# Sixteen output projections moved in among the gate and up products, the second norm in the last attention slots, and Wq and Wo kept in bf16 in DRAM

### What is the reference?

```python
# h = layernorm(x);  x: (4, 4096, 2048) f32
q = rmsnorm((h @ Wq).reshape(b, s, 16, 128)); k = rmsnorm((h @ Wk).reshape(b, s, 4, 128))
v = (h @ Wv).reshape(b, s, 4, 128)
attn = softmax(causal(q @ k.T * 128 ** -0.5))
x = x + (attn @ v) @ Wo + h
y = layernorm(x)
g = silu(y @ fp8(gate_w) * gate_scale)        # gate_w, up_w: (2048, 6144)
u = (y @ fp8(up_w)) * up_scale
x = x + ((g * u) @ fp8(down_w)) * down_scale  # down_w: (6144, 2048)
```

### Which lines change?

The feed-forward loses its program block of its own and follows in the same one. The last 16 output pieces run one after the first half of each of the first 16 gate and up slices. The second norm works in half rows of 1,024 columns, applied by VectorE and no longer by ScalarE: 12 half rows of the first 1,024 tokens as fillers of slots 30 and 31, 4 after slot 31, 16 among slices 8 to 11 and 17 to 20. The normalized rows are transposed into four buffers `yT` instead of `y2T`. Wq and Wo are stored in bf16 in DRAM (`wqd`, `wod`) during the first pass over each and read from there afterwards. The down stage has six buffers for loads (`oc`) and four for results (`ot`) where four served for both, and the whole scale row is loaded once.

```diff
 def q_no(g):
@@ -81,12 +86,40 @@
     return 2 * g if g < 2 else fill_base(g - 2)
...
+FF0 = fill_base(NSLOT) + 4
...
     return fill_base(g) + 2 * has_q(g) + w % 2
+def tp_no(k):
+    if k < 12:
+        return fill_base(30 + k // 6) + 2 + k % 6
+    if k < 16:
+        return fill_base(NSLOT) + k - 12
+    if k < 24:
+        return FF0 + 9 + (k - 16) // 2 + (k - 16)
+    return FF0 + 24 + k - 24
+def tp_slice(k):
+    j = (k - 16) // 2
+    return 8 + j if j < 4 else 13 + j
+def apply_step(k):
+    if k < 12:
+        return 30 + k // 6, fill_end(30 + k // 6, 2 + k % 6) - 3
+    return 31, 24 + k - 12
 
...
@@ -546,36 +581,47 @@
...
-    qraw = sb("qraw", 1024, F32, 166 * KB)
-    qsq = sb("qsq", 1024, BF16, 170 * KB)
-    qr = sb("qr", 1024, F32, 172 * KB)
+    qraw = sb("qraw", 1024, F32, 160 * KB)
+    qsq = sb("qsq", 1024, BF16, 164 * KB)
+    qr = sb("qr", 1024, F32, 168 * KB)
+    qh = [sb(f"qh{i}", 1024, BF16, at_kb * KB) for i, at_kb in enumerate((172, 174, 166))]
...
-    wot = [sb(f"wot{i}", 8 * 512, BF16, (144 + 8 * i) * KB) for i in range(2)]
-    yrow = [sb(f"yrow{i}", D, F32, (96 + 8 * i) * KB) for i in range(2)]
-    yn = [sb(f"yn{i}", D, BF16, (186 + 4 * i) * KB) for i in range(2)]
-    y2T = sb("y2T", DC * TOK, BF16, 0)
+    yrow = [sb(f"yrow{i}", 1024, F32, (186 + 4 * i) * KB) for i in range(2)]
+    yn = [sb(f"yn{i}", 1024, BF16, (194 + 2 * i) * KB) for i in range(4)]
+    yT = [sb(f"yT{i}", DC * 512, BF16, at_kb * KB) for i, at_kb in enumerate((80, 96, 64, 144))]
     gbuf = [sb(f"gbuf{i}", DC * 256, U8, (160 + 8 * i) * KB) for i in range(2)]
     ubuf = [sb(f"ubuf{i}", DC * 256, U8, (164 + 8 * i) * KB) for i in range(2)]
+    fuse_lo = sb("fuse_lo", 32 * 1024, BF16, 0)
+    fuse_hi = sb("fuse_hi", 16 * 1024, BF16, 112 * KB)
+    gact = [sb(f"gact{i}", 512, BF16, (198 + i) * KB) for i in range(2)]
+    dbuf = [sb(f"dbuf{i}", 8 * 512, U8, (186 + 4 * i) * KB) for i in range(3)]
+    dsB = sb("dsB", D, F32, 80 * KB)
+    oc = [sb(f"oc{i}", 512, F32, (88 + 2 * i) * KB) for i in range(6)]
+    ot = [sb(f"ot{i}", 512, F32, (100 + 2 * i) * KB) for i in range(4)]
+    GB = bank[0:2]
+    UB = bank[2:4]
+    def fuse(i):
+        return fuse_lo[:, i * 1024:(i + 1) * 1024] if i < 32 else fuse_hi[:, (i - 32) * 1024:(i - 31) * 1024]
...
@@ -611,6 +664,13 @@
                 sp.wait_ge(d_fill, wo_no(w) + 1)
                 sp.dma_start(out=x1d[ob * 128:(ob + 1) * 128, cb * 512:(cb + 1) * 512], in_=pc[p][:, :]).then_inc(x1_out[p], 16)
...
+            for g in range(8):
+                if g in (2, 3):
+                    sp.wait_ge(wq4_in[g - 2], 16)
+                    sp.dma_start(out=wqd[g], in_=wq_slice(g)[:, :]).then_inc(wq4_out, 16)
+                else:
+                    sp.wait_ge(wq_in[g % 2], 16 if g < 2 else 16 * (g // 2))
+                    sp.dma_start(out=wqd[g], in_=wq_slice(g)[:, :]).then_inc(wq_out[g % 2], 16)
...
                 sp.dma_start(out=pc[p][:, :], in_=x[r * 128:(r + 1) * 128, cb * 512:(cb + 1) * 512]).then_inc(pc_in[p], 16)
+                if w < 16 and w % 4 == 1:
+                    for h in range(2):
+                        sp.wait_ge(wo_in[h], 16 * (w // 4 + 1))
+                        sp.dma_start(out=wod[w // 4, h], in_=wos[h][:, :]).then_inc(wo_out[h], 16)
...
+            def final(y):
+                ob, fc = out_at(y)
+                sp.wait_ge(d_out, y + 1)
+                sp.dma_start(out=out[ob * 128:(ob + 1) * 128, fc * 512:(fc + 1) * 512], in_=ot[y % 4][:, :]).then_inc(out_done[y % 4], 16)
...
+            sp.wait_ge(t_u, 2 * NICG)
+            sp.dma_start(out=dsB[:, :], in_=dsc.broadcast_to([128, D])).then_inc(ds_in, 16)
+            for y in range(64):
+                ob, fc = out_at(y)
+                if y >= 6:
+                    sp.wait_ge(d_out, y - 5)
+                sp.dma_start(out=oc[y % 6][:, :], in_=x1d[ob * 128:(ob + 1) * 128, fc * 512:(fc + 1) * 512]).then_inc(oc_in[y % 6], 16)
+                if y >= 4:
+                    final(y - 4)
+            for y in range(60, 64):
+                final(y)
...
                 else:
                     pool.wait_ge(t_fill, q_no(g - 4) + 2)
                 c = g % 8
-                pool.dma_start(out=wq_slice(g)[:, :],
-                               in_=wq[:, c * 256:(c + 1) * 256].rearrange("(dc p) f -> p dc f", p=128)).then_inc(wq_in[g % 2], 16)
+                if g < 10:
+                    pool.wait_ge(wq_out[g % 2], 16 * (g // 2 - 1))
+                if g < 8:
+                    pool.dma_start(out=wq_slice(g)[:, :],
+                                   in_=wq[:, c * 256:(c + 1) * 256].rearrange("(dc p) f -> p dc f", p=128)).then_inc(wq_in[g % 2], 16)
+                else:
+                    if g == 8:
+                        pool.wait_ge(wq4_out, 32)
+                        pool.wait_ge(wq_out[0], 48)
+                        pool.wait_ge(wq_out[1], 48)
+                    pool.dma_start(out=wq_slice(g)[:, :], in_=wqd[c]).then_inc(wq_in[g % 2], 16)
 
...
-                sems, _ = wo_count(cb)
-                if 0 < cb < 13:
+                if cb:
                     pool.wait_ge(t_fill, wo_no(4 * cb - 1) + 1)
...
-                    pool.dma_start(out=wo_bufs(cb)[h][:, :],
-                                   in_=wo[h * 1024:(h + 1) * 1024, c * 512:(c + 1) * 512].rearrange("(hd p) f -> p hd f", p=128)
-                                   ).then_inc(sems[h], 16)
+                    if cb < 4:
+                        if cb:
+                            pool.wait_ge(wo_out[h], 16 * cb)
+                        pool.dma_start(out=wos[h][:, :],
+                                       in_=wo[h * 1024:(h + 1) * 1024, c * 512:(c + 1) * 512].rearrange("(hd p) f -> p hd f", p=128)
+                                       ).then_inc(wo_in[h], 16)
+                    else:
+                        if cb == 4:
+                            pool.wait_ge(wo_out[h], 64)
+                        pool.dma_start(out=wos[h][:, :], in_=wod[c, h]).then_inc(wo_in[h], 16)
 
             def residual(w):
                 ob, cb, p = piece(w)
...
@@ -665,6 +758,32 @@
                 pool.wait_ge(pc_in[p], 16 * (w // 3 + 1))
                 pool.tensor_scalar(pc[p][:, :], pc[p][:, :], ra[:, r:r + 1], rb[:, r:r + 1],
                                    ALU.mult, ALU.subtract).then_inc(p_res, 1)
+            def gate_up(hf, ich):
+                c = hf * ICH + ich
...
             load_wq(4)
@@ -677,22 +796,28 @@
                     residual(2 * g - 15)
                     if g % 2:
                         load_wo((g - 7) // 2)
-            load_wo(13)
-            for w in range(48, 56):
-                residual(w)
-            load_wo(14)
-            pool.wait_ge(a_ring, sum_entry(31) + 1)
-            pool.wait_ge(d_qh, NSLOT)
-            for i in range(2):
-                cols = slice(i * 256, (i + 1) * 256)
-                pool.dma_start(out=gbuf[i].bitcast(FP8)[:, :],
-                               in_=gw[:, cols].rearrange("(dc p) f -> p dc f", p=128)).then_inc(gu_in[i], 16)
-                pool.dma_start(out=ubuf[i].bitcast(FP8)[:, :],
-                               in_=uw[:, cols].rearrange("(dc p) f -> p dc f", p=128)).then_inc(gu_in[i], 16)
-            load_wo(15)
-            for w in range(56, 64):
-                residual(w)
+                if g == 30:
+                    pool.wait_ge(d_qh, NSLOT)
+                    pool.wait_ge(t_ring, score_entry(29, 31) + 1)
+                    gate_up(0, 0)
+            pool.wait_ge(t_ring, score_entry(31, 31) + 1)
+            gate_up(0, 1)
+            for hf in range(2):
+                for ich in range(2, ICH):
+                    if hf == 0 and ich < 18:
+                        residual(46 + ich)
+                        if ich in (5, 9, 13):
+                            load_wo(12 + (ich - 1) // 4)
+                    gate_up(hf, ich)
+                    if ich >= ICH - 3:
+                        down(hf, ich - (ICH - 3))
+                for n in range(3, 24):
+                    down(hf, n)
+                    if hf == 0 and n in (12, 16):
+                        gate_up(1, (n - 12) // 4)
 
         @blk.tensor
         def _(pe):
...
                 chunk, k = divmod(w, 16)
...
+                        mm.then_inc(t_fill, 1)
+                    yield
+            def transposed(k):
+                f = tp_no(k)
+                pe.wait_ge(d_fill, f - 1)
+                pe.wait_ge(d_apply2, k + 1)
+                src = yn[k % 4] if k < 16 else yn[k % 2]
+                for c in range(8):
+                    mm = pe.transpose(psF[f % 2].bitcast(BF16)[:, c * 128:(c + 1) * 128], src[:, c * 128:(c + 1) * 128], ident[:, :])
+                    if c == 7:
...
@@ -743,6 +879,9 @@
                 if g >= 8:
                     yield from output(2 * g - 16)
                     yield from output(2 * g - 15)
+                if g >= 30:
+                    for k in range(6 * (g - 30), 6 * (g - 29)):
```

(198 more changed lines are left out.)

288 lines of the change are left out of this document (46 added, 242 removed).

### What does the profiler show before the change?

One profiled execution on the slowest core, in us unless ns is written; L12 is line 12 of the kernel. 1 busy time (PEld: TensorE's weight loads), 2 busy tenths in 40 slices (PEclk: granted clock), 3 DMA queues, 4 the chain that ended last, 5 costly groups with the idle time before them and its releaser, 6 DMA issues.

```text
span 3596.5 us, 43735 instructions; the slowest of 8 cores (3551.2 to 3596.5 us)
## 1 busy us (share of the span) xinstructions
PE 3283.4 (91%) x15558; PEld 1505.3 (42%) x15808; DVE 1076.5 (30%) x1755; ACT 1044.8 (29%) x1223; POOL 367.2 (10%) x286
## 2 busy tenths in 40 slices
PE   5998788899999976299999999999999999999998
PEld 3443344444444432144444444444444444444443
DVE  5652556566666653111111110111111111110111
ACT  2443556677778874111111100000000000000000
POOL 1000012112111111200000010000000000000000
PEclk9999899999999998699999999999999999999999
DMA  9535256746644336937777574689467666774675
GB/s 215 167 115 71 36 91 99 130 83 98 102 77 71 59 63 140 134 43 63 53 59 70 36 44 33 83 95 101 68 38 42 39 36 39 41 45 43 89 93 87
DMA packets 398482, 277.92 MB, mean 77 GB/s; under 512 B 205888, under 2 KB 357824, under 8 KB 391616
## 3 DMA queue, kind: packets, MB, share of 16 engines
q0 software_dynamic: 351904, 146.98, 49.5%
q1 hardware_dynamic: 45216, 119.74, 11.2%
q10 hardware_dynamic: 1152, 8.39, 0.7%
HBM read 535.28 MB, written 37.75 MB: 159 GB/s over the span
## 4 chain that ended last, share of the span: by engine, by line
PE 50%; DMA 5%; DVE 1%; issue 0%; SPq 0%; DVEq 0%; POOL 0%; POOLq 0%
PE psS L1160 18%; PE psS L1166 18%; PE psS L1187 7%; PE psF L1187 4%; PE psAV L1187 3%; DMA out<-oc 3%; DMA oc<-x1d 1%; DMA ubuf<-uw 1%; DVE oc L1220 0%; DVE dtmp L1217 0%; PE psAV L1140 0%; SPq L1088 0%; DVE fuse L1203 0%; POOL gbuf L1103 0%; DVEq L1219 0%
## 5 line engine op out<-in xcount | busy, mean ns | idle before, releaser
L1160 PE MATMUL psS<-y2T,gbuf 128*128 128x512 bf16 x3009 | 692.6, 380 | 11.2 <-DMA ubuf<-uw 3.9
L1166 PE MATMUL psS<-y2T,ubuf 128*128 128x512 bf16 x3010 | 690.0, 379 | 3.3
L966 ACT ACTIVATE pr<-psS,biasC 128x1024 bf16<-128x1024 f32 (+3 forms) x640 | 613.6, 984 | 242.9 <-PE psS L770 203.6
L1231 ACT ACTIVATE gact<-psS,gs_sb 128x512 bf16<-128x512 f32 x192 | 131.9, 687 | 1492.9 <-PE psS L1160 1492.9
L1203 DVE SCALAR_TENSOR_TENSOR fuse<-psS,us_sb,gact 128x512 bf16<-128x512 f32 x192 | 144.1, 750 | 1187.9 <-PE psS L1166 1187.9
L1160 PEld LDWEIGHTS psS<-y2T,gbuf 128*128 128x128 fp8e4 x3072 | 301.0, 98 | 370.9 <-issue 12.7
L1166 PEld LDWEIGHTS psS<-y2T,ubuf 128*128 128x128 fp8e4 x3072 | 300.5, 98 | 362.5
L770 PE MATMUL psS<-qh,khat 128*128 128x512 bf16 (+3 forms) x1260 | 345.6, 355 | 49.2 <-ACT qr L957 38.3
L892 DVE TENSOR_TENSOR acc<-acc,pr 128x1024 bf16<-128x1024 bf16 (+3 forms) x544 | 333.6, 613 | 124.4 <-ACT pr L966 76.1
L786 PE MATMUL psAV<-pr,vtok 128*128 128x512 bf16 (+3 forms) x1258 | 338.9, 351 | 17.8 <-DVE pr L876 15.8
L1187 PE MATMUL psS<-dbuf,fuse 128*128 128x512 fp8e4 x1536 | 339.6, 379 | 2.5 <-DVE fuse L1203 2.5
(11 more groups left out here) (96 smaller groups left out, 1921.0 us busy)
## 6 DMA issues: line engine op xcount, KB each, us to landing
xrow<-x SPq DMA_DIRECT2D x32, 1024.0 KB, 7.0
wqs<-wq POOLq DMA_DIRECT2D x30, 1024.0 KB, 20.8
wos<-wo POOLq DMA_DIRECT2D x28, 1024.0 KB, 18.9
gbuf<-gw POOLq DMA_DIRECT2D x48, 512.0 KB, 15.9
ubuf<-uw POOLq DMA_DIRECT2D x48, 512.0 KB, 20.4
dbuf<-dw POOLq DMA_DIRECT2D x48, 512.0 KB, 12.0
pc<-x SPq DMA_DIRECT2D x64, 256.0 KB, 3.8
x1d<-pc SPq DMA_DIRECT2D x64, 256.0 KB, 3.8
```

The lines of the kernel that those rows point to most:

```text
L966: act.activation(out=pair(pr[n % 4][:, :])[:, :, c0:512], in_=pair(psS[e % 2][:, :])[:, :, c0:512], func=AF.Exp, bias=biasC[:, 0:1], scale ...
L1160: mm = pe.matmul(GB[n % 2], gbuf[w].bitcast(FP8)[:, dc * 256 + sub * 128:dc * 256 + (sub + 1) * 128], y2T[:, dc * TOK + toks.start:dc * TO ...
L1166: mm = pe.matmul(UB[n % 2], ubuf[w].bitcast(FP8)[:, dc * 256 + sub * 128:dc * 256 + (sub + 1) * 128], y2T[:, dc * TOK + toks.start:dc * TO ...
L1231: act.activation(out=gact[n % 2][:, :], in_=GB[n % 2], func=AF.Silu, scale=gs_sb[:, icg:icg + 1]).then_inc(a_silu, 1)
```

### What were the times without the change?

| | |
|---|---|
| time, median of 3 runs | 3583.04 us (3580.25 to 3678.07) |
| the profiled execution: its time, its span | 3598.04 us, 3596.5 us |
| TensorE busy | 3283.4 us, 91% |
| VectorE, ScalarE, GpSimd busy | 1076.5, 1044.8, 367.2 us |
| projection matmuls (L733): TensorE idle ahead of them | 69.5 us, 68.4 us of it for Wo |
| gate matmuls (L1160): count, busy | 3009, 692.6 us |
| down matmuls (L1187) on psF: idle ahead of them | 15.2 us, for VectorE's `oc` (L1220) |
| median from issue to landing: `wqs` and `wos` (1 MB), `gbuf`, `ubuf` (0.5 MB) | 20.8, 18.9, 15.9, 20.4 us |

### What did the forecast say?

TensorE, busy for 91% of the span, was taken to bound the kernel. Net 97 us after attention, 10 us Wo in bf16, 10 us down stage, 10 us end make 127 us: 3583 - 127 = 3456 us, range 3430 to 3500 us.

### Did it help?

Change in run time: -2.7%.

The changed kernel takes 3494.44 us in the median of four runs (3475.84 to 3769.62), against 3585.78 us for the kernel before; the ratio is 0.9733 with a 95% interval of 0.9678 to 0.9788. It is faster, by 2.7%.

A forecast was written before the change was run, and what follows sets the result against it.

The forecast's parts named there:

- 98 us of idle time: Between the last attention slot and the first gate product: TensorE's idle time, mostly waiting for Wo, would go, 98 us.
- 15 for the clock: Same stretch: 262 projections at 0.287 us each would cost 0.230 us, as gate matmuls do, a gain of about 15 us.
- 10 for the hand-over: After slot 31: attend and four evacuations, a cost of 10 us set against the gain.
- The idle time and the low clock of the tail: After attention: projections moved behind gate products would remove 98 us of idle time and about 15 us of slow clock.
- The price of the norm in slots 30 and 31: Slots 30 and 31: VectorE gets twelve applies and twelve evacuations, a cost of 6 us.
- Wo in bf16: Earlier slots: reading Wo in bf16 from DRAM would take 10 us off the waits for Wo.
- The down stage and the end: Added output buffers save 10 us of waits in the down stage; loads not tied to stores save about 10 at the end.
- The end: From TensorE's last matmuls to the end, 21 us through store, reload and store; about 10 us of that would go.
- The strongest way to slower: Weight stores on SyncE's queue delay residual pieces; sixteen projections stall gate products 9 us each: 144 us, 3600 us total; slower 0.02.
- a gain of 4: Slots 8 to 31: 10 us gained from Wo in bf16, less 6 us for VectorE's applies and evacuations.

### Why was the prediction right, and where its sum was off?

The prediction said: the gain comes from the stretch between the last attention slot and the first gate product, where sixteen output projections ran alone and TensorE waited for Wo; with them among gate products the idle time and the low clock go. That is the main cause of the measured 0.9733. From the last Exp of attention to the end of the first gate half the mean over the cores fell from 840.1 to 740.3 us, 99.8 of the 110.3 us that the mean span lost, and TensorE's idle time in it fell from 92.7 to 10.0 us. The step was forecast at 98 us of idle time, plus 15 for the clock, less 10 for the hand-over, 103 us.

What brings those 100 us is shown by undoing parts of the change. With the pieces in front of the gate products again, and all else as in the changed kernel, the stretch took 33 us more and the kernel 3513.39 us (ratio 0.9775; its interval overlaps that of 0.9733). With the bf16 copies also undone it took 61 us more, and the kernel 3557.49 us (0.9848). With the copies alone undone it took the same 740 us, and the kernel 3491.54 us (0.9709). So the interleaving is enough by itself: it brings 62 of the 100 us when Wo comes as f32. With the copies there it brings 33, since they had shortened the same wait by 28. The other 39 us need neither: they come with the norm and transposes gone from the tail, the first gate weights loaded ahead and the two blocks made one. Between those three no run divides the 39 us, and they also cost: slots 30 and 31 grew from 88.5 to 109.7 us with f32 loads.

Point by point:

- The idle time and the low clock of the tail: right, and well sized (99.8 against 103 us: 82.7 us of idle time, 11.6 us of clock, and 4.9 us of transposes that only moved to slots 30 and 31). The wait did not move to the gate or up products: their waits in the first 200 us are 1.7 and 0.5 us.
- The price of the norm in slots 30 and 31, put at 6 us for VectorE's twelve applies and evacuations: the two slots grew by more. With bf16 copies they take 79.8 us in the old order and 95.2 us with the norm moved in, with f32 loads 88.5 and 109.7 us. (These kernels differ in the early gate loads too, which fall in the same slots.) Half of the 15 us and two fifths of the 21 us are TensorE's own work: the transposes moved in, and the prediction gave them no price there. TensorE's busy time in the two slots rises by 7.7 and 8.3 us, its idle time by 7.7 and 12.9 us. So 6 us was low for the waits, and the larger miss is the term that was left out. In the changed kernel TensorE's new group in the two slots, and VectorE's two (busy time, mean ns, idle time ahead):

```profile
L871 PE MATMUL psF<-ident,yn 128*128 128x128 bf16 x96 | 11.4, 222 | 5.2 <-DVE yn L1105 5.1
L1105 DVE TENSOR_SCALAR yn<-yrow,mv,rstd 128x1024 bf16<-128x1024 f32 x15 | 12.3, 819 | 9.2 <-DMA yrow<-x1d 9.0
L1113 DVE COPY yT<-psF 128x1024 bf16<-128x1024 bf16 x12 | 8.2, 683 | 0.0
```

  VectorE has 20.5 us of work, 0.82 us an apply, and 9.0 us in which, in order, it waited for the half row to land, with the sums of the attention weights behind it.
- Wo in bf16, put at 10 us in earlier slots: about right in slots 30 and 31 (108.8 us without the copies, 95.4 with, 13 us), but the prediction took it as a gain of its own in the sum and left the stores out. Without the copy of Wq, whose stores are new work in the first slots, the mean span over cores and executions was 3453.2 us, with it 3459.3, and the kernel took 3473.95 us (0.9636). Together the two copies change nothing that the time of the whole kernel can tell.
- The down stage and the end, put at 10 + 10 us: 18.8 us came, but the sum is right by luck. TensorE's waits for the output pieces fell from 16.4 to 0.4 us in the mean of the cores, 16 us and not 10. The end was misread: the 21 us are counted from the last matmuls on the chain that ended last, and TensorE ran on beside the store and the reload, until 9.3 us before the end on that core and 7.9 us in the mean. It now ends 4.3 us before the end, which is 3.6 us and not 10. And a wait for down weights that was not there before, 5.4 to 11.7 us on four of the eight cores, takes 4.5 us of the mean back. That leaves some 4 of the 18.8 us unplaced; no run changed this part alone.
- The strongest way to slower, stores that hold up the residual pieces and sixteen stalls of 9 us: TensorE waited 0.2 us ahead of the pieces in all sixteen slices together.

So the forecast of 127 us had 110 in the mean of the cores. Of the missing 17 us, 3 lie in the stretch after attention, 7.5 in slots 8 to 31 (a gain of 4 was forecast, a loss of 3.5 came), 4.4 in the first eight slots and 1 in the down stage. The kernel's time, that of the slowest core, fell by 91 us in the medians. That is less than 110 because of which executions were profiled: the one of the kernel before took 3598.04 us, 12 us over its median, and that of the changed kernel 3490.24 us, 4 us under its own. The slowest core does not explain it, as it is 25 us over the mean of the cores in the one and 27 us in the other. In the changed kernel that is core 6, and 9 of its 27 us come from slots 0 to 7 (161.8 us there against 152.5 us in the mean, at a granted clock of 0.74, where core 4 has about 0.88).

### What carries over to other kernels?

A wait has one price however many remedies are aimed at it: in the stretch after attention faster loads were worth 28 to 39 us while the projections stood alone, and nothing once other matmuls ran in between. Before adding up two remedies, ask whether the second still has a wait to shorten, and what it costs elsewhere (here the kernel was some 6 us quicker without one of the two copies). Work that is moved keeps its price: the transposes left an idle stretch and took 8 us of TensorE's time where it had less to spare. An idle stretch can have several chains close to each other; taking away its longest wait, of 43 us, by an order of loads gave 12 us, while giving TensorE other work there, with loads as slow, gave 62. And the chain that ended last shows when its own work left an engine, not when the engine stopped.

### What did the hardware show that had not been expected?

Two cores of the changed kernel ran slots 0 to 7 at a lower granted clock than the other six (161.8 and 161.9 us against 147.8 to 150.6 us), with the same work and nearly the same waits. Core 6, then core 4, from 352 us (stretch, its length, busy time of PE, PEld, DVE, ACT and POOL with counts, granted clock, share of the DMA engines, GB/s):

```profile
352.00:433.00 81.00, 65.72 (x262) 28.81 (x268) 39.27 (x79) 38.79 (x47) 2.28 (x2) 0.74 0.53 91
433.00:500.00 67.00, 54.27 (x221) 23.93 (x224) 30.33 (x63) 35.46 (x41) 1.62 (x3) 0.74 0.46 145
```

```profile
352.00:433.00 81.00, 62.03 (x294) 29.02 (x293) 45.23 (x92) 44.66 (x54) 2.83 (x3) 0.88 0.52 109
433.00:500.00 67.00, 54.50 (x256) 25.35 (x255) 35.77 (x71) 37.56 (x44) 5.73 (x5) 0.87 0.36 122
```

In 81 us core 6 did 262 matmuls and core 4 did 294, and both were busy about 62 to 66 us of it. Core 6 waited no longer: from 352 to 515 us, 18.0 us for ScalarE's `qr` and 11.2 us for VectorE's masking, against 16.9 and 12.8 us on core 4. The clock has two levels, 1.2 and 2.4 GHz, so 0.74 is a mean over stretches at either. "HAM oscillation — how this bites in real kernels", in the Trainium skill's page "TensorE: Matmul & The Clock Gate", describes such a going to and fro after waits for DMA; here the waits were for ScalarE and VectorE, and why only some cores fell is not settled. It was seen on two of eight cores in two of the three profiled kernels that store Wq (this one, cores 6 and 7, and the kernel before with the copies, cores 0 and 1), and over all eight slots on none of the 40 cores of the five that don't. The third kernel with the stores had none, so they are suspected and not shown.

A 1 MB half column of Wo lands in a median of 8.4 us when it comes as bf16 in rows of 8 KB, against 18.9 us when it is read as f32 and cast, and the gate weights, whose own loads were not changed, land in 9.4 instead of 15.9 us. Of the changed kernel's page, in the part on DMA issues (count, KB each, us to landing):

```profile
wqs<-wqd POOLq DMA_DIRECT2D x24, 1024.0 KB, 11.2
wos<-wod POOLq DMA_DIRECT2D x24, 1024.0 KB, 8.4
gbuf<-gw POOLq DMA_DIRECT2D x48, 512.0 KB, 9.4
ubuf<-uw POOLq DMA_DIRECT2D x48, 512.0 KB, 14.0
```

and of the page before:

```profile
wqs<-wq POOLq DMA_DIRECT2D x30, 1024.0 KB, 20.8
wos<-wo POOLq DMA_DIRECT2D x28, 1024.0 KB, 18.9
```

Which part of the change the gate loads owe this to is not settled: they land in 11.6 us with the copies undone and the pieces interleaved, in 11.1 us with the copies alone added to the kernel before, and in 14.0 us with the copies and the pieces in front. TensorE hardly waited for them: in the whole first gate half of the changed kernel its idle time ahead of the gate and up products is 3.1 and 1.8 us.
